# A weight piece moved forward in SyncE's DMA order, cross stage of a one-core decoder layer

**Trace summary.** The page is one execution under the profiler, slowest core; times in us unless marked ns, Lnnn a source line. Parts: engine busy times, 40 slices in busy tenths (PEclk is TensorE's granted clock), DMA queues, the critical chain, the costliest instruction groups (busy, mean ns, idle before and its releaser), DMA issues. The chain is left out here.

```text
span 1218.7 us, 25407 instructions
## 1 busy us (share of the span) xinstructions
PE 1030.6 (85%) x9588; PEld 776.0 (64%) x9604; DVE 812.1 (67%) x1487; ACT 652.0 (53%) x1188; POOL 644.8 (53%) x584
## 2 busy tenths in 40 slices
PE   6689999999999999999745899999999953777675
PEld 6568888888888888888522666666666621333332
DVE  6687776666566657667433576767676645888884
ACT  5554555555454554546521566767676642555553
POOL 3664666566565656756524234444444334566653
PEclk9899999999999999999886899999999976899998
DMA  9042643333233233316607677677766200000000
GB/s 345 26 173 104 255 154 125 139 127 122 99 139 129 88 130 139 138 71 222 220 24 156 165 154 185 151 184 154 193 142 150 48 19 32 18 26 17 26 26 27
DMA packets 51135, 147.57 MB, mean 121 GB/s; under 512 B 10448, under 2 KB 24272, under 8 KB 39760
## 3 DMA queue, kind: packets, MB, share of 16 engines
q1 hardware_dynamic: 42288, 86.93, 26.4%
q0 software_dynamic: 8064, 58.72, 13.1%
q10 hardware_dynamic: 672, 0.40, 0.1%
HBM read 120.46 MB, written 25.17 MB: 119 GB/s over the span
## 5 line engine op out<-in xcount | busy, mean ns | idle before, releaser
L1291 DVE TENSOR_REDUCE mx<-Sm 128x4 f32<-128x768 f32 x128 | 122.5, 957 | 70.6 <-PE Sm L1032 68.5
L282 PE MATMUL Qb<-a_xTh,WqH 128*128 128x256 f32 x512 | 147.3, 288 | 1.1 <-DVE a_vl L800 0.8
L283 PE MATMUL Qb<-a_xTl,WqH 128*128 128x256 f32 x512 | 146.5, 286 | 0.0
L284 PE MATMUL Qb<-a_xTh,WqL 128*128 128x256 f32 x512 | 146.2, 286 | 0.0
L627 POOL TENSOR_TENSOR a_pr<-a_pr_plain,a_ph 128x512 fp32r<-128x512 f32 x64 | 83.8, 1309 | 110.1 <-ACT a_ph L447 109.9
L740 DVE TENSOR_TENSOR a_turned<-Qb,sinS 64x512 f32<-64x512 f32 (+1 forms) x144 | 94.9, 659 | 64.4 <-PE Qb L284 46.9
L1130 ACT ACTIVATE x_ex<-Se 128x768 f32<-128x768 f32 x128 | 103.7, 810 | 61.9 <-PE Se L1032 61.9
L609 POOL TENSOR_TENSOR a_ql<-a_rot,a_qh 128x512 fp32r<-128x512 f32 x64 | 84.0, 1317 | 99.5 <-ACT a_qh L467 99.3
L459 ACT ACTIVATE Lb<-Lb 128x512 f32<-128x512 f32 x64 | 37.2, 582 | 170.6 <-PE Ob L354 170.6
L367 PE MATMUL Yb<-a_WoH,a_oH 128*128 128x512 f32 x256 | 103.6, 405 | 5.5 <-POOL a_oN L605 5.5
L282 PEld LDWEIGHTS Qb<-a_xTh,WqH 128*128 128x128 f32 x512 | 99.5, 194 | 4.9 <-DVE a_vl L800 2.0
(11 more groups left out here) (202 smaller groups left out, 2867.3 us busy)
## 6 DMA issues: line engine op xcount, KB each, us to landing
a_WoH<-wo_parts POOLq DMA_DIRECT2D x28, 1024.0 KB, 5.2
a_WoL<-wo_parts POOLq DMA_DIRECT2D x28, 1024.0 KB, 7.2
K<-k_parts SPq DMA_DIRECT2D x32, 256.0 KB, 7.0
q_parts<-x_qp SPq DMA_DIRECT2D x16, 384.0 KB, 3.1
k_parts<-x_kp SPq DMA_DIRECT2D x16, 384.0 KB, 3.9
Q<-q_parts SPq DMA_DIRECT2D x16, 384.0 KB, 5.6
a_w_stage<-in_gateT SPq DMA_DIRECT2D x8, 704.0 KB, 4.1
x_w_stage<-in_gateT SPq DMA_DIRECT2D x8, 704.0 KB, 6.0
```

The source lines that it names most:

```text
L282: pe.matmul(out, w_hi(k), xTh[:, k, :], start=(k == 0), stop=False)
L283: pe.matmul(out, w_hi(k), xTl[:, k, :], start=False, stop=False)
L284: mm = pe.matmul(out, w_lo(k), xTh[:, k, :], start=False, stop=(k == KD - 1))
L1291: dve.tensor_reduce(mx[:, half, at:at + 4].rearrange("p (j a) -> p j a", j=2), Sm[:, :, 0:2 * WIN].rearrange("p j (a c) -> p j a c", a=2), ...
```

**Starting point.**

| what | us |
|---|---|
| median of 3 runs | 1220.41 |
| lowest, highest | 1219.98, 1224.02 |
| profiled execution, its own time | 1220.54 |
| its span | 1218.7 |
| TensorE busy | 1030.6 (85%) |
| VectorE busy | 812.1 (67%) |
| ScalarE busy | 652.0 (53%) |
| GpSimd busy | 644.8 (53%) |

**Reference program.**

```python
x = x + attn(layernorm(x), ...)
x = x + xattn(layernorm(x), ctx_2048, ...)   # 8 heads, band of +-64; the cross stage
x = x + ffn(x, gate_w, down_w, ...)          # bit_linear: weights rounded to -1, 0, 1

def xattn(mask, encodings, ...):
    x = transpose(mask, (0, 2, 1))
    q, k, v = split(x @ w_in.T + b_in, 3)    # 8 heads of 16
    scores = where(band, q k^T / sqrt(16), neg)
    o = transpose(softmax(scores) v @ w_out.T + b_out)
    y = relu(o) * encodings                  # encodings = ctx_2048
    return einsum("nit,io->not", y, w_ct) + b_ct

def weight_quant(w):
    scale = 1.0 / clip(mean(abs(w)), 1e-05)
    return clip(round(w * scale), -1, 1) / scale
```

**Change tried.** In each step of the cross stage SyncE now issues the load of weight piece b+1 directly after the maxima rows of b+1, ahead of the store of the query parts of b+3 and of the load of context rows b-1. Before, it came after both. Size, source, target buffer and wait are as they were.

```diff
@@ -1257,14 +1257,14 @@
                     spread("k", K, K_RUNS, b + 2, k_kept, k_in)
                 if real(b + 1):
                     maxima_rows(b + 1, 0)
+                if 0 <= b + 1 < len(PIECES):
+                    wait(sp, w_whole, b)
+                    load_piece(sp, dram, b + 1, w_stage[(b + 1) % 2]).then_inc(w_in[(b + 1) % 2], 16)
                 if real(b + 3):
                     keep("q", qp, b + 3, q_low, q_in, Q_IN, q_kept)
                 if real(b - 1):
                     wait(sp, y_ready, b - 1)
                     sp.dma_start(ctxb[:, :], dram["ctx"][b - 1]).then_inc(ctx_in, 16)
-                if 0 <= b + 1 < len(PIECES):
-                    wait(sp, w_whole, b)
-                    load_piece(sp, dram, b + 1, w_stage[(b + 1) % 2]).then_inc(w_in[(b + 1) % 2], 16)
 
             steps(step)
```

**Outcome.** The kernel now needs 1.6% less time.

| | before | after |
|---|---|---|
| median, us | 1220.2 (4 runs) | 1201.76 (4 runs) |
| lowest, highest | 1219.53, 1224.02 | 1201.6, 1202.36 |
| span of the profiled execution | 1218.7 | 1199.8 |

The ratio is 0.9844, with a 95% interval of 0.9829 to 0.986: 18.4 us faster by the medians, 17 to 21 by the interval. The forecast was 1207.7 us with a range down to 1202.5; the direction was right and the gain larger than forecast.

A forecast was written before the change was run, and what follows sets the result against it. The prediction put ScalarE's wait for the scaled piece, not all of VectorE's 33.3 us, on the cross stage's path: 1220.4 - 13.2 + 0.5 = 1207.7 us, range 1202.5 to 1214.0.

The forecast's parts named there:

- The piece is issued 5.4 us earlier, and VectorE's wait for it goes nearly wholly: Cross stage, 12 steps: piece issued near 749.05 instead of 754.50, so nearly all VectorE's 33.3 us of DMA wait goes.
- A step shrinks by ScalarE's wait, 13.2 us in all, not by VectorE's 33.3: Cross stage, steps carrying a piece: only ScalarE's wait for the scaled piece is on the path, 9.5 + 3.7 = 13.2 us.
- The sum, 13.2 us less 0.5: Whole kernel: 1220.4 us less 13.2 of ScalarE's waits plus 0.5 given back, making 1207.7 us.
- Something is given back where the query parts and later spreads follow the piece, 0.5 us: Cross stage queue: query parts and later spreads now follow 704 KB, costing an estimated 0.5 us in all.
- The way to the other side, the maxima rows held up by the piece behind them: Cross stage: 12 steps each wait 1.5 us or more for shifted scores beyond the gain; 1225 to 1230 us; slower 0.04.

**Why the gain was forecast too small.**

**The main cause.** In each of twelve steps of the cross stage a weight piece of 512 to 768 KB was issued last, behind the query parts, and came too late: VectorE stood idle for it 12 times, 33.3 us in all, ScalarE behind it for 13.2 us, and TensorE behind both. Issued behind the maxima rows, 4.45 us ahead of the query parts, it is there when it is needed. All these waits are gone, and the twelve steps take 224.92 us in place of 243.67. That is 18.75 us shorter, where the profiled spans differ by 18.9 (what is gained ahead of these steps, 1.4 us, is nearly lost again behind them, 1.2). With the pieces loaded a whole step early into a third buffer, but issued at the old place in the queue, the first eight steps took 148.6 us, as with the change (148.9) and not as before (163.1). So it is the awaited piece, and not relief for the transfers that it used to share the turn of the step with.

**The piece is issued 5.4 us earlier, and VectorE's wait for it goes nearly wholly.** Right: it was 5.42 us earlier, counted from the start of the next step, and VectorE waited 33.3 us for pieces before and none after.

**A step shrinks by ScalarE's wait, 13.2 us in all, not by VectorE's 33.3.** Right where TensorE keeps its clock: steps 3 to 7 shrank by 1.65, 0.93, 1.46, 1.43 and 1.49 us, ScalarE's waits there were 1.60, 0.87, 1.43, 1.37 and 1.44. Step 1 shrank by 0.45 us at full clock though ScalarE did not wait in it; it is small. Most of VectorE's idle time was slack, since ScalarE had to finish the third exponential anyway before it could copy the piece.

**The sum, 13.2 us less 0.5.** Here the prediction failed: the term was taken for the whole gain, and it was 5.5 us short (13.25 us of waits, 18.75 us of shorter steps). The wait was priced once, by its length, and it had a second price that the sum put at nothing without a reason: TensorE's clock. In step 0 of the kernel before TensorE stood idle for 2.93 us behind the piece. The granted clock fell to 0.50 (1.2 in place of 2.4 GHz) in the middle of that idle stretch and was still there for the first 5.3 us of the work behind it; 44 matmuls took 5.33 us where they take 2.90 at full clock, which is 2.4 us. In step 2 it was 1.3 us more (20.10 busy us against 18.79 in a like step). Together 3.7 of the 5.5 us in these two traces. Of the remaining 1.8 us, 1.1 lie in step 11, where ScalarE had not waited at all: TensorE stopped there for 0.72 us inside the values matmuls, with no releaser in the trace, and its next matmuls start 7.29 us after the step's start in place of 6.20. Why it stopped is open. The rest is small sums of both signs. The granted clock stood in the page of before, as an 8 in the slice from 670 to 701 us (a 9 in the like slice after), and could have been asked for by step.

**Is it the idle time that lets the clock fall?** Several things bear on it. With matmuls added to the idle stretches of steps 0 and 2 alone, these two steps kept the full clock and the kernel became 0.9 to 5.0 us faster though TensorE had more to do and the piece was as late as before; its mean granted clock over eleven executions, though, was hardly higher (0.9485, against 0.9476 over 25). With matmuls in all twelve idle stretches no step of the trace fell below clock 1.00, and over ten executions 7.9 us less clock time was lost than over thirteen of the kernel before (interval 3.9 to 11.9); this is the strongest of them. And over the eight traces of this case, VectorE waited for a piece in 47 steps without such filling, and the clock fell in 7 of them (steps 0 and 2 in one trace, 4 and 10, 0 and 3, and 10 in others); 49 steps did not wait or were filled, and it fell in none. In the Trainium skill, the page "TensorE: Matmul & The Clock Gate", section "HAM oscillation — how this bites in real kernels", tells of the same double price: TensorE waits for a DMA, is throttled meanwhile, and begins its next stretch at half rate. These traces agree with the double price, with 2.4 us on top of the 2.93 us of idle time in step 0. The kernel on that page of the Trainium skill pays it on every tile of its loop; here it was 7 steps of 47. In one of the seven the idle stretch ahead of the fall was a stop of TensorE of 1.72 us that the trace ascribes to nothing, and in a second such a stop of 1.33 us stood ahead of a wait of 1.49; so it may be idle time of TensorE, of whatever origin, that counts. Idle time alone does not decide it, though. Step 3 had the same idle time as step 2 (1.58 and 1.61 us) and kept its clock, and so did the changed kernel behind 1.75 us of waiting for keys. Why it strikes 7 steps of 47 stays open. Averaged over executions the change itself gave back 4.6 us of lost clock time (59.4 us lost over eight executions of the changed kernel, 64.0 over 38 of the kernel before; interval 0.6 to 8.6). Not all of that is time on the path: the two half-clock stretches of the trace before lost 5.1 us of clock time, and 3.7 us of TensorE's work. With all stretches filled the kernel was no faster (ratio 0.9994, 0.9978 to 1.0009), so the extra matmuls seem to cost about what the falls had cost.

**A part that stays open.** Such stops of TensorE add up, within the twelve steps, to 0 and 1.2 us in the two traces of the changed kernel, to 0.7 us in the trace of before, and to 1.3 to 5.0 us in the traces of kernels in which some or all pieces were still waited for. Whether the place of the piece has a part in them wasn't tried.

**Something is given back where the query parts and later spreads follow the piece, 0.5 us.** The query parts landed in 3.2 us (3.1 before). A new wait of TensorE for a spread of the keys came up in two places (1.38 us ahead of step 1, 0.77 us ahead of step 2). That is more than 0.5 us, but it lies in the first steps and not in the later ones. The changed kernel's second trace shows it again (1.75 and 1.12 us). With the gate pieces a step early at the old place one such wait came up too (0.91 us ahead of step 1), so the new place in the queue is not its only cause; when the first steps run faster, they seem to reach their keys before these have landed.

**The way to the other side, the maxima rows held up by the piece behind them.** It did not happen: they landed in 2.9 us (median, longest 5.5), against 3.1 (longest 5.0) before. The Trainium skill, page "DMA: Bandwidth & Descriptors", section "Two DMAs through the same engine are not ordered", says that descriptors within one queue of one DMA engine start in order but are pipelined. The medians do not speak against that; no run here tests whether a later one can finish first.

**Where the gain ends.** From step 2 on, a step with a piece is now as long as one without, 18.91 us, in nine of ten steps (19.23 in the tenth), and TensorE is busy for 18.72 of them. No engine waits for a piece any more, so issuing it earlier still has nothing left to shorten here.

**What to carry to other kernels.**

A wait for a load costs its share on the path, and where TensorE stands idle behind it, now and then (7 steps of 47 here) a stretch at half clock as well: ask for the granted clock step by step before adding up waits, and count a like step at full clock as the floor. A step of the same loop that lacks the awaited item gives that floor without any model: 18.91 us here, and the waiting steps fell to it or within 0.4 us of it (1.1 us in the second trace of the changed kernel). So the floor would have priced the change better than the sum of one engine's waits: steps 2 to 11 of the trace before lie 15.1 us above ten times the floor, they shrank by 14.7, and ScalarE's waits in them are 12.1. For steps 0 and 1, which hold less work, there was no such floor. In a queue that waits in program order, place each transfer by when its consumer comes and not by which data it belongs to.

**What the runs showed of the hardware.**

TensorE's granted clock fell in 7 of 47 steps in which VectorE waited for a piece, not in the same steps from one execution to the next, and cost 1.3 to 2.9 us of TensorE time each (busy time against a like step at full clock). Idle stretches from 1.3 to 2.95 us stood ahead of the falls, singly or two close together; in the one looked at closely the clock was 0.50 from 677.39 to 684.21 us, which begins while TensorE still stood idle. A wider scatter goes with the waits for pieces: beside the experiments 25 and 13 single executions of the kernel before spread over 1218.31 to 1229.62 and 1218.47 to 1226.26 us, and twice four of the changed kernel over 1201.6 to 1202.36 and 1201.29 to 1204.36. Part of the scatter is the clock: over the 25 and the 13 executions of the kernel before, the time and the mean granted clock of the execution (0.938 to 0.953) correlate at -0.64 and -0.57, so that the clock, wherever in the kernel it fell, goes with about a third to two fifths of the variance.
